# A graph network's first layer: a finished part of x1 is read one group of gathers sooner, its transpose and its finish stand earlier in their queues, and the last projection has a bank of its own

## The chip, the cores and the metric

The kernel runs on one core of one Trainium2 chip. The metric is the device time of one execution in microseconds (us), as the median of several runs. TensorE is PE, VectorE is DVE, ScalarE is ACT, GpSimd is POOL and SyncE is SP in what follows; "PEld" are PE's weight loads, and "SPq" is the queue from which SP issues transfers.

## What is computed

Two layers of a graph network over 12500 nodes of 128 features and 212500 edges (source, destination sorted, one of 16 relations). `segment_sum` adds what the edges bring to their destination node.

```python
# layer 0: relational, 16 relations from 8 bases
W = jnp.einsum('rb,bio->rio', w_comp, weight)
h = jnp.einsum('ni,rio->rno', x, W)
msg = h[etypes, src]
x1 = layernorm(x + segment_sum(msg, dst, N) + h_bias)
# layer 1: mean over the neighbours
agg = segment_sum(x1[src], dst, N) / maximum(deg, 1)
out = layernorm(x1 + x1 @ W_self + b_self + agg @ W_neigh)
```

## The kernel before, in words

**Gathers.** The edges are cut into chunks of 128 and groups of 8 chunks: 208 groups. For each chunk POOL issues one indirect DMA that gathers 128 rows. In the first layer's groups 0 to 19 a row is a node's x (lines 1640 and before). From group 20 (`PLAIN`) on a row is taken from a table (`x_x_rows` in the rows of the profile) of 256 columns: x, and beside it x1 or zeros (line 1644). So a gather of the first layer can bring a source's x1 for the second layer too, if that node's x1 has been finished and stored by then. The x1 of edges whose source was not ready is fetched in the second layer, by a "late" gather of its own (line 1671, `picked_mem`). The late edges are packed into chunks, and how many chunks there are is worked out ahead, from `front(h)`: the number of parts that half group h may read.

**Parts.** The nodes are finished in parts of 256 (`PART`), 49 of them. Part k needs the first `done_at(k)` groups: 6, 10, 14, 18, 23, 27, ... to 205, and 208 for the last. Since 17 edges go to 16 nodes or so, one part in four has five groups, the others four. Only parts 0 to 43 (`FRONT`) go into the table.

**The chain of a part.** With d = `done_at(k)`, the last gather that part k needs is the last one of group d-1. Behind it come: the sums of that group on PE (line 2257), a copy on ACT (1723), the projection on PE through the 8 bases (2297, `project`), 16 or 20 additions into the totals on DVE (1909, `add_sums`), a copy of the part on ACT (1701, `stage_part`), its transpose on PE (2225, `turn_part`), x + sums and the statistics on DVE (1771 to 1791, `part_done`), the normalisation on ACT (1694), and on SP the store into the table (1531), the store into x1_rows (1533) and that of the degrees (1524). POOL waits for the landing of the store into the table (semaphores `laid1`) ahead of the first gather of the half group from which on the part may be read.

**What sets the order.** Every engine has one queue, written out by a Python loop over the groups g, and works through it in order. PE's loop for g: every fourth group the relations' weights for groups to come (2244, `scale_by_relation`, which waits for DVE's coefficients); the sums of the first half, with those for the second layer from group 20 on (2257, 2269); the transpose of a part, if g = d+1; the sums of the second half; in odd groups a count (2277); the projection, if g = d-1. DVE's loop for g: in even groups the additions of a pair's windows (1896, `add_pair_windows`, which wait for 2277); the sums of a finished run of groups, if g = d (1909); `part_done`, if g = d+1; one-hots of the relations, if g is 1 above a multiple of four (1857); and the coefficients of group g+2 (1864, 1870, `scale`), which in odd groups end with a count (1877).

**Line numbers** are those of the kernel before. In the rows of an instruction order the kernel after the change is 3 lines further down.

Of the kernel before, what the change touches and what calls it, by code (L numbers as in the profile page):

```python
# [22 lines left out]
ALU = mybir.AluOpType  # L23
# [7 lines left out]
SPAN = 21  # L31
# [8 lines left out]
TPP = 2  # L40
PART = TPP * P
PLAIN = 20
READABLE = 7
RUN = 5
HELD = 2
FRONT = 44
# [11 lines left out]
def gnn_kernel(nc, x_in, src, dst, etype, weight, w_comp, h_bias, w_neigh, w_self, b_self, x1_rows, out):  # L58
# [42 lines left out]
    def done_at(k):  # L101
        return groups if k == last_part else (17 * (k + 1) + 2 * per_group - 1) // per_group

    def readable(h):
        return per_group * (max(h - READABLE, 2) // 2 - 1)

    def front(h):
        return 0 if h < 2 * PLAIN else min(FRONT, readable(h) // 17)

    assert per_group % 2 == 0 and all((readable(h) * 3856) >> 16 == readable(h) // 17 for h in range(2 * groups))  # L110
    assert all(2 * done_at(front(h) - 1) + READABLE <= h < 2 * done_at(front(h)) + READABLE
               for h in range(2 * PLAIN, 2 * groups) if front(h) < FRONT)
# [64 lines left out]
    with ctx:  # L177
# [176 lines left out]
        tps = [pb(f"tps{i}", [P, TPH, P]) for i in range(2)]  # L354
# [163 lines left out]
        with nc.Block(no_gpsimd_drain=True) as block:  # L518
# [75 lines left out]
            def _(dve):  # L594
# [42 lines left out]
                dve.wait_ge(s_dl, 6)  # L637
                nc.vector.tensor_scalar(half_v[:, :], half_i[:, :], -float(READABLE), 2.0, ALU.add, ALU.max).then_inc(s_dl, 1)
                nc.vector.tensor_scalar(picked_later, count_i[:, 0:etiles], float(PLAIN), None,
# [562 lines left out]
        with nc.If(in_order):  # L1202
# [52 lines left out]
            runs = []  # L1255
# [5 lines left out]
            run_of = {g: r for r, (r0, r1, k, first) in enumerate(runs) for g in range(r0, r1)}  # L1261
# [4 lines left out]
            turned_at = {done_at(k) + 1: k for k in range(all_parts)}  # L1266
            out_at = dict(turned_at)
# [3 lines left out]
            assert runs[0][1] == 2 and done_at(0) == 6 and done_at(1) == 10  # L1271


            ybank1 = tps[1][:, :, :].rearrange("p t e -> p (t e)")
            windows = [y[:, 0:2 * 2 * DUOS * SPAN].rearrange("p (k w n) -> p k w n", k=2, w=2 * DUOS) for y in ybank]

            def sums_col(g):
# [39 lines left out]

            def windows_of(g):
                return windows[g // 2 % 2][:, :, g % 2 * DUOS:(g % 2 + 1) * DUOS]

            def kept_at(g):
                return g - runs[run_of[g]][0]
# [42 lines left out]
            for k in range(all_quads):  # L1365
                last = quad_done_at(k) - 1
                if last < first_packed:
                    last += HELD
                else:
                    q, h = unit_of(last - first_packed)  # L1370
                    last = group_of(first_col[q] + sum(piece(q, h)) - 1)
# [89 lines left out]
            with nc.Block(no_gpsimd_drain=True) as block:  # L1461
# [302 lines left out]
                def _(dve):  # L1764
# [29 lines left out]
                    def part_done(k):  # L1794
                        if k >= 2:
                            dve.wait_ge(stored1[k % 2], stores(k - 2))
                            if k - 2 < FRONT:
                                dve.wait_ge(laid1[k % 2], 16 * (k // 2))
                        add_windows(n1, k, tps[1])
                        after(dve, n1.zeroed, 2 * (k - 1))  # L1800
                        quad_stats(n1, k)
                        quad_factors(n1, k)
# [96 lines left out]
                    def add_sums(g):  # L1899

                        starts = starts_of(g)
                        dve.wait_ge(w1.y_done, run_of[g] + 1)
                        after(dve, w1.group_added, g)
                        for c in range(duos_of(g)):
                            target = mem[:, bass.ds(starts[c] + SHIFT, SPAN)]
                            y0 = sums_col(g) + c * SPAN
                            if c:
                                dve.wait_ge(w1.rmw, g * (DUOS - 1) + c)
                            add = nc.vector.tensor_tensor(target, target, ybank1[:, y0:y0 + SPAN], ALU.add)  # L1909
                            add.then_inc(w1.rmw if c < duos_of(g) - 1 else w1.group_added, 1)  # L1910

                    def mark_early():
# [39 lines left out]
                    nc.vector.memset(mem[:, nodes_p:nodes_p + 2 * SHIFT], 0.0).then_inc(marked, 1)  # L1952
                    dve.wait_ge(marked, 1)
                    for g in range(groups + 6):
                        if g % 2 == 0 and 2 <= g <= groups:
                            add_pair_windows(g - 2)
                            add_pair_windows(g - 1)
                        if g in run_ends:
                            for e in range(*runs[run_ends[g]][0:2]):
                                add_sums(e)  # L1960
                        if g in out_at:
                            part_done(out_at[g])
                        if g % HALF == 1 and g // HALF + 1 < 2 * bodies:
                            relations_onehot(g // HALF + 1)
                        if g + 2 < groups:
                            scale(g + 2)
                        if g == PLAIN - UNROLL:
                            mark_early()
                        if g == PLAIN + UNROLL:
                            mark_held()  # L1970
# [247 lines left out]
                def _(pe):  # L2218
# [3 lines left out]
                    def turn_part(k):  # L2222
                        pe.wait_ge(n1.staged, k + 1)
                        for j in range(part_tiles(k)):
                            last = nc.tensor.transpose(tps[1][:, j, :], stage[:, j, :], ident[:, :])
                        last.then_inc(n1.product, 1)
# [13 lines left out]
                    def scale_by_relation(m):  # L2240
                        after(pe, w1.a_ready, m * HALF)
                        pe.wait_ge(w1.eoh_ready, m + 1)
                        for q in range(HALF):
                            last = nc.tensor.matmul(wcp[:, m % 2, q, :], eoh[:, m % 2, q, :],  # L2244
                                                    wc_blk[:, :, :].rearrange("p c b -> p (c b)"), start=True, stop=True)
                        last.then_inc(w1.wc_ready, 1)
# [4 lines left out]
                    def sum_half(g, h):  # L2251
                        if h == 0:
                            after(pe, w1.z_copied, g - 1)
                            pe.wait_ge(w1.a_ready, g + 1)
                        rows_arrived(w1, g, h)
                        for c in half_of(g, h):
                            last = nc.tensor.matmul(zwins[g % 2][:, c // HALF, c % HALF // 2], slot_rows(g, c), a[:, g % 4, c],  # L2257
                                                    start=(c % 2 == 0), stop=(c % 2 == 1 or c == real_chunks(g) - 1))
                        if h:
                            last.then_inc(w1.z_done, 1)  # L2260
# [20 lines left out]
                    def project(r):  # L2281

                        r0, r1, k, first = runs[r]
                        pe.wait_ge(w1.z_copied, r1)
                        if first:
                            after(pe, n1.added, k)
                        else:
                            pe.wait_ge(w1.group_added, r0)
                        if r == 1:
                            pe.wait_ge(s_loopc, len(quads) - 1)  # L2290
                        if r == 2:
                            pe.wait_ge(s_loopc, len(quads))
                        duos = (r1 - r0) * DUOS if r1 < groups else (last_group - r0) * DUOS + duos_of(last_group)
                        kept = zsb[:, 0:r1 - r0].rearrange("p u w b n -> p (u w) b n")
                        y0 = sums_col(r0)
                        for b in range(n_bases):
                            last = nc.tensor.matmul(ybank1[:, y0:y0 + duos * SPAN].rearrange("p (w n) -> p w n", n=SPAN),  # L2297
                                                    wb[:, b, :], kept[:, 0:duos, b, :],
                                                    start=(b == 0), stop=(b == n_bases - 1))
                        last.then_inc(w1.y_done, 1)  # L2300

                    scale_by_relation(0)
                    for g in range(groups):
                        if g % HALF == 2 and g // HALF + 1 < 2 * bodies:
                            scale_by_relation(g // HALF + 1)
                        sum_half(g, 0)
                        early_half(g, 0)
                        if g in turned_at:
                            turn_part(turned_at[g])
                        sum_half(g, 1)  # L2310
                        early_half(g, 1)
                        if g % 2:
                            count_pair(g // 2)
                        if g + 1 in run_ends:
                            project(run_ends[g + 1])
                        if g in loops_at:
                            turn_loops(loops_at[g])
# [134 lines left out]
        with nc.Else():  # L2452
# [3 lines left out]
            w, n = Sweep("_g"), Norm("_g")  # L2456
# [243 lines left out]
```

## Time and profile before

| | |
|---|---|
| median of 3 runs | 3185.05 us (3184.51 to 3190.93) |
| the profiled execution, its own time | 3189.88 us |
| its span, first to last instruction | 3188.5 us |
| POOL, busy | 2391.8 us in 2528 instructions |
| PE, busy | 2287.2 us |
| DVE, busy | 1557.9 us |
| ACT, busy | 334.1 us |
| 16 DMA engines, mean busy share | 4 tenths in the first layer, 2 in the second |

How to read it: busy time is the sum of an engine's instructions. POOL's instructions here are almost all gathers, and each is followed by about 0.3 us of issue, which counts as idle.

### The profile page before, as it was taken

The page shows a single profiled execution, that of the slowest core. Times are in us where ns is not written, and L with a number is a line of the kernel's source. Part 1 is how long each engine was busy: PE and PEld are TensorE (multiplying, and loading weights), DVE is VectorE, ACT ScalarE, POOL GpSimd, SP SyncE. Part 2 cuts the span into 40 slices and gives each one's busy share as a digit, 9 for nine tenths or more (in the row PEclk, how much of TensorE's full clock was granted, in tenths as well). Part 3 has the DMA queues.
Part 4 walks back from the last instruction along what each step waited for, and adds up shares of the span by engine and source line. Part 5 has one row for each costly group of instructions (what it writes and reads, how often), then busy time and mean ns, then how long its engine had stood idle before and what let it go on. Part 6 is the DMA issues. An engine that isn't in the chain of part 4 may idle for free. (4 is left out here: it accounts for less than half of the span.)

```text
span 3188.5 us, 36471 instructions
## 1 busy us (share of the span) xinstructions
PE 2287.2 (72%) x11654; PEld 2071.9 (65%) x11654; DVE 1557.9 (49%) x4527; ACT 334.1 (10%) x668; POOL 2391.8 (75%) x2528
## 2 busy tenths in 40 slices
PE   2678888888888888888888888864555555555455
PEld 1567777777777778887777887854444444444444
DVE  6453343334333333344333333346677777777345
ACT  2111111111111111111111111100000000000011
POOL 7777777777777777777777777777777777777775
PEclk9876666676666665567666666665565556566576
DMA  4944444444444344444444444332222222222323
GB/s 117 330 129 122 121 121 121 116 122 121 122 125 122 115 122 120 120 120 122 126 120 118 120 122 120 112 83 53 63 68 68 63 63 70 67 73 70 92 80 79
DMA packets 257565, 345.54 MB, mean 108 GB/s; under 512 B 47072, under 2 KB 190021, under 8 KB 257366
## 3 DMA queue, kind: packets, MB, share of 16 engines
q0 software_dynamic: 104528, 263.42, 29.7%
q1 hardware_dynamic: 127398, 66.86, 7.2%
q10 hardware_dynamic: 25440, 12.85, 1.3%
q8 instruction: 95, 1.56, 0.2%
q14 instruction: 104, 0.85, 0.1%
HBM read 311.40 MB, written 44.38 MB: 112 GB/s over the span
## 5 line engine op out<-in xcount | busy, mean ns | idle before, releaser
L1644 POOL DMA_INDIRECT rows<-x_x_rows,src_t x1501 | 1425.3, 950 | 459.7 <-issue 455.7
L2257 PE MATMUL zps<-acc,rows 128*128 128x168 f32 x3322 | 833.0, 415 | 206.5 <-DMA rows<-x_x_rows,src_t 188.4
L2257 PEld LDWEIGHTS zps<-acc,rows 128*128 128x128 f32 x3322 | 715.2, 266 | 238.6 <-DMA rows<-x_x_rows,src_t 122.4
L1671 POOL DMA_INDIRECT rows<-x_rows,picked_mem x695 | 657.6, 946 | 211.8 <-issue 211.5
L2379 PE MATMUL zps<-acc,rows 128*128 128x128 f32 x1390 | 323.2, 406 | 406.9 <-DMA rows<-x_rows,picked_mem 394.0
L2269 PEld LDWEIGHTS yps<-oh,rows 128*128 128x128 f32 x3002 | 579.0, 278 | 0.0
L2379 PEld LDWEIGHTS zps<-acc,rows 128*128 128x128 f32 x1390 | 278.8, 298 | 441.9 <-DMA rows<-x_rows,picked_mem 273.8
L2269 PE MATMUL yps<-oh,rows 128*128 128x21 f32 x3002 | 537.1, 322 | 0.0
L1896 DVE TENSOR_TENSOR acc<-acc,yps 128x42 f32 (+1 forms) x831 | 163.1, 196 | 592.4 <-PE yps L2277 460.4
L1909 DVE TENSOR_TENSOR acc<-acc,tps 128x21 f32 x831 | 146.9, 177 | 540.2 <-PE tps L2297 379.3
L2297 PE MATMUL tps<-acc,picked_mem 128*128 128x336 f32 (+3 forms) x816 | 340.8, 585 | 27.5 <-ACT acc L1723 27.5
L1870 DVE TENSOR_TENSOR acc<-oh,tps 128x1344 f32<-128x1344 f32 x208 | 323.2, 1554 | 29.3 <-PE tps L2244 1.8
L1723 ACT COPY acc<-zps 128x672 f32<-128x672 f32 x208 | 148.4, 714 | 1399.4 <-PE zps L2257 1380.6
L2297 PEld LDWEIGHTS tps<-acc,picked_mem 128*128 128x128 f32 x816 | 199.0, 254 | 146.7 <-issue 90.5
L2109 DVE TENSOR_TENSOR acc<-place_b,tps 128x1024 bf16<-128x1024 bf16 x190 | 230.1, 1211 | 0.0
L2023 DVE TENSOR_TENSOR acc<-acc,zps 128x128 f32 (+1 forms) x448 | 119.9, 268 | 224.7 <-PE zps L2379 139.7
L1671 POOL DMA_INDIRECT rows<-x_rows,src_t x144 | 136.6, 948 | 49.1 <-issue 43.6
L2244 PE MATMUL tps<-wc_blk,acc 128*128 128x64 f32 x416 | 88.8, 386 | 73.3 <-DVE acc L1870 61.4
L2244 PEld LDWEIGHTS tps<-wc_blk,acc 128*128 128x128 f32 x416 | 83.9, 296 | 79.3 <-DVE acc L1870 64.7
L2372 PE MATMUL zps<-oh,rows 128*128 128x21 f32 x320 | 73.8, 380 | 85.5 <-DMA rows<-x_rows,src_t 85.5
L1640 POOL DMA_INDIRECT rows<-in_x_dram,src_t x112 | 107.3, 958 | 34.1 <-issue 33.8
L2372 PEld LDWEIGHTS zps<-oh,rows 128*128 128x128 f32 x320 | 70.2, 325 | 89.7 <-DMA rows<-x_rows,src_t 53.4
(295 smaller groups left out, 1527.6 us busy)
## 6 DMA issues: line engine op xcount, KB each, us to landing
rows<-x_x_rows,src_t POOLq DMA_INDIRECT x1501, 2.7
erep<-in_edge_type_dram SPq DMA_DIRECT2D x207, 64.0 KB
x_x_rows<-zrow ACTq DMA_DIRECT2D x20, 576.0 KB, 3.6
x_x_rows<-in_x_dram SPq DMA_DIRECT2D x20, 576.0 KB
rows<-x_rows,picked_mem POOLq DMA_INDIRECT x695, 2.5
x_rows<-xout SPq DMA_DIRECT2D x49, 128.0 KB
xin<-in_x_dram SPq DMA_DIRECT2D x48, 128.0 KB
out_dram<-xout SPq DMA_DIRECT2D x24, 256.0 KB, 2.4
```

The lines of the kernel that those rows point to most:

```text
L1644: gather = pool.indirect_dma_start(out=wide_rows[:, g % WIDE_SLOTS, c, :], out_offset=None, in_=table, in_offset=bass.IndirectOffsetOnAxis ...
L1671: pool.indirect_dma_start(out=rows[:, j % SLOTS, c, :], out_offset=None, in_=x1_rows[0:n_nodes, :], in_offset=bass.IndirectOffsetOnAxis(ap ...
L1723: nc.scalar.copy(zsb[:, kept_at(g)].rearrange("p (h w) b n -> p h (w b n)", h=2), zduos[g % 2]).then_inc(w1.z_copied, 1)
L1870: nc.vector.tensor_tensor(a[:, g % 4], oh1[:, g % 6].unsqueeze(2).to_broadcast([P, CPG, n_bases, SPAN]), wcp[:, m % 2, g % HALF, :].rearra ...
L1896: add = nc.vector.tensor_tensor(target, target, windows_of(g)[:, first:2, c, :], ALU.add)
L1909: add = nc.vector.tensor_tensor(target, target, ybank1[:, y0:y0 + SPAN], ALU.add)
L2109: nc.vector.tensor_tensor(to_lane[:, t % UNROLL], place_b[:, 0, at].unsqueeze(2).to_broadcast([P, CPG, P]), lanes_p.unsqueeze(1).to_broadc ...
L2244: last = nc.tensor.matmul(wcp[:, m % 2, q, :], eoh[:, m % 2, q, :], wc_blk[:, :, :].rearrange("p c b -> p (c b)"), start=True, stop=True)
L2257: last = nc.tensor.matmul(zwins[g % 2][:, c // HALF, c % HALF // 2], slot_rows(g, c), a[:, g % 4, c], start=(c % 2 == 0), stop=(c % 2 == 1 ...
L2269: last = nc.tensor.matmul(windows_of(g)[:, 0, c // 2], wide_rows[:, g % WIDE_SLOTS, c, d:2 * d], oh1[:, g % 6, c], start=(c % 2 == 0), sto ...
L2297: last = nc.tensor.matmul(ybank1[:, y0:y0 + duos * SPAN].rearrange("p (w n) -> p w n", n=SPAN), wb[:, b, :], kept[:, 0:duos, b, :], start= ...
L2379: last = nc.tensor.matmul(sums_of(j, c0, P), rows[:, j % SLOTS, c, :], oh2[:, j % 4, c, :], start=(c == c0), stop=(c == c0 + n - 1))
```

## The change

Four edits. `READABLE` goes from 7 to 5 half groups: part k may be read from half group 2d+5 on where it was 2d+7, with d = `done_at(k)`, and the planner counts the late gathers by that. PE turns a part ahead of group d+1's sums, not between their halves. DVE finishes a part ahead of a pair's additions, not behind them. The last projection writes into bank `tps[0]`, which holds the relations' coefficients until then, and no longer waits for the additions of the run before it.

```diff
-READABLE = 7
+READABLE = 5
...
-            ybank1 = tps[1][:, :, :].rearrange("p t e -> p (t e)")
+            ybanks = [t[:, :, :].rearrange("p t e -> p (t e)") for t in tps]
...
+            def bank_of(r):
+                return ybanks[0] if r == len(runs) - 1 else ybanks[1]
...
                     for g in range(groups + 6):
+                        if g in out_at:
+                            part_done(out_at[g])
                         if g % 2 == 0 and 2 <= g <= groups:
                             add_pair_windows(g - 2)
                             add_pair_windows(g - 1)
                         if g in run_ends:
                             for e in range(*runs[run_ends[g]][0:2]):
                                 add_sums(e)
-                        if g in out_at:
-                            part_done(out_at[g])
...
                         if first:
                             after(pe, n1.added, k)
-                        else:
+                        elif r == 1:
                             pe.wait_ge(w1.group_added, r0)
...
+                        if g in turned_at:
+                            turn_part(turned_at[g])
                         sum_half(g, 0)
                         early_half(g, 0)
-                        if g in turned_at:
-                            turn_part(turned_at[g])
                         sum_half(g, 1)
```

On POOL, from the first gather out of the table on (group 20), with the semaphores that each waits for; `laid1` are the stores into the table, of even and of odd parts. Before:

```order
L1644 DMA rows<-x_x_rows,src_t 128x256 [waits laid1_1,table_in,laid1_0,late_seen,z_done_o1]
L1644 DMA rows<-x_x_rows,src_t 128x256 x7
L1644 DMA rows<-x_x_rows,src_t 128x256 [waits z_done_o1]
L1644 DMA rows<-x_x_rows,src_t 128x256 x3
L1644 DMA rows<-x_x_rows,src_t 128x256 [waits laid1_1]
```

After the change:

```order
L1647 DMA rows<-x_x_rows,src_t 128x256 [waits laid1_1,table_in,laid1_0,late_seen,z_done_o1]
L1647 DMA rows<-x_x_rows,src_t 128x256 x3
L1647 DMA rows<-x_x_rows,src_t 128x256 [waits laid1_1]
```

The wait for part 3 moved from the second half of group 21 to the second half of group 20: eight gathers sooner. Every later part's wait moved by eight gathers likewise. The late gathers at line 1671 become 688, from 695; no other number of gathers changes.

On DVE, around the finish of a part whose group d+1 is even; `xout` is the part's x + sums, line 1896 the pair's additions (eight of them, of which the last stands here). Before:

```order
L1896 ISA
L1896 TENSOR_TENSOR acc<-acc,yps 128x2x21
L1771 TENSOR_TENSOR xout<-xin,tps 128x256
L1777 BN_STATS stats<-xout 128x6 x2
L1782 BN_AGGR mv<-stats 128x2 x2
L1789 RECIPROCAL rstd<-std 128x2
L1791 SCALAR_TENSOR_TENSOR shift<-mv,rstd 128x2
L1864 TENSOR_TENSOR oh<-rel_t,lane 128x168
```

After the change:

```order
L1880 TENSOR_TENSOR counts_mem<-oh 128x168
L1774 TENSOR_TENSOR xout<-xin,tps 128x256
L1780 BN_STATS stats<-xout 128x6 x2
L1785 BN_AGGR mv<-stats 128x2 x2
L1792 RECIPROCAL rstd<-std 128x2
L1794 SCALAR_TENSOR_TENSOR shift<-mv,rstd 128x2
L1884 TENSOR_LOAD base
L1899 ISA
L1899 TENSOR_TENSOR acc<-acc,yps 128x2x21
```

The finish now stands ahead of the eight additions, straight behind the counts. Where d+1 is odd there are no additions between, and DVE's order is what it was.

On PE, around the transpose of a part where d is 1 above a multiple of four; line 2244 is `scale_by_relation`, 2257 and 2269 are the sums of a half, 2225 is the transpose. Before:

```order
L2277 MATMUL yps<-counts_mem,ones_b 128x168
L2244 MATMUL tps<-wc_blk,acc 128x64 x4
L2257 MATMUL zps<-acc,rows 128x168 x4
L2269 MATMUL yps<-oh,rows 128x21 x4
L2225 MATMUL tps<-ident,stage 128x128 x2
L2257 MATMUL zps<-acc,rows 128x168 x4
```

After the change:

```order
L2280 MATMUL yps<-counts_mem,ones_b 128x168
L2247 MATMUL tps<-wc_blk,acc 128x64 x4
L2228 MATMUL tps<-ident,stage 128x128 x2
L2260 MATMUL zps<-acc,rows 128x168 x4
L2272 MATMUL yps<-oh,rows 128x21 x4
```

The transpose moved ahead of the eight matmuls of one half, and stays behind `scale_by_relation`.

## Rows read from the trace of the kernel before

**Rows 1.** Page of the profile: POOL's costliest group.
```profile
L1644 POOL DMA_INDIRECT rows<-x_x_rows,src_t x1501 | 1425.3, 950 | 459.7 <-issue 455.7
```
**Rows 2.** Waits on POOL: us in total, times, longest.
```profile
POOL rows L1671 <- DMA x_rows<-xout: 5.5, 1, 5.5
...
POOL rows L1644 <- DMA x_x_rows<-xout: 3.4, 3, 1.8
```
**Rows 3.** Line 1531, all 44 stores: ns min/median/max, first and last start.
```profile
L1531 SPq DMA_DIRECT2D x_x_rows<-xout x44: 359/360/382, 134.0 to 1919.9; - x44
```
**Rows 4.** Timeline of part 25: start us, us, what, count [idle before].
```profile
1130.32 0.95 POOL L1644 DMA_INDIRECT rows<-x_x_rows,src_t  x1 [0.30 <-issue]
...
1148.51 1.14 DVE L1909 TENSOR_TENSOR acc<-acc,tps 128x21 f32 x4 [0.41 <-DVE acc L1909]
...
1150.02 1.55 DVE L1870 TENSOR_TENSOR acc<-oh,tps 128x1344 f32<-128x1344 f32 x1
...
1151.49 0.42 DVE L1771 TENSOR_TENSOR xout<-xin,tps 128x256 f32<-128x256 f32 x1
...
1154.55 0.36 SPq L1531 DMA_DIRECT2D x_x_rows<-xout  x1
...
1166.70 0.95 POOL L1644 DMA_INDIRECT rows<-x_x_rows,src_t  x1 [0.30 <-issue]
```
**Rows 5.** Timeline of part 22.
```profile
999.88 0.95 POOL L1644 DMA_INDIRECT rows<-x_x_rows,src_t  x1 [0.30 <-issue]
...
1021.67 0.33 DVE L1877 TENSOR_TENSOR counts_mem<-oh 128x168 bf16<-128x168 f32 x1
...
1023.49 1.19 DVE L1896 TENSOR_TENSOR acc<-acc,yps 128x42 f32 x4 [0.38 <-DVE acc L1896]
...
1024.68 0.42 DVE L1771 TENSOR_TENSOR xout<-xin,tps 128x256 f32<-128x256 f32 x1
...
1027.75 0.36 SPq L1531 DMA_DIRECT2D x_x_rows<-xout  x1
```
**Rows 6.** Timeline of part 30.
```profile
1342.73 0.95 POOL L1644 DMA_INDIRECT rows<-x_x_rows,src_t  x1 [0.30 <-issue]
...
1366.86 1.97 PE L2244 MATMUL tps<-wc_blk,acc 128*128 128x64 f32 x8 [4.29 <-DVE acc L1870]
...
1372.53 0.67 PE L2225 MATMUL tps<-ident,stage 128*128 128x128 f32 x2
...
1376.48 0.36 SPq L1531 DMA_DIRECT2D x_x_rows<-xout  x1
...
1379.06 0.95 POOL L1644 DMA_INDIRECT rows<-x_x_rows,src_t  x1 [0.30 <-issue]
```
**Rows 7.** Timeline of part 8, which has five groups.
```profile
408.10 0.95 POOL L1644 DMA_INDIRECT rows<-x_x_rows,src_t  x1 [0.30 <-issue]
...
436.39 0.37 SPq L1531 DMA_DIRECT2D x_x_rows<-xout  x1
```
**Rows 8.** Timeline: stores of parts 12 and 29, and the gathers behind them.
```profile
612.79 0.36 SPq L1531 DMA_DIRECT2D x_x_rows<-xout  x1
...
615.00 0.95 POOL L1644 DMA_INDIRECT rows<-x_x_rows,src_t  x1 [0.31 <-DMA x_x_rows<-xout]
...
1335.52 0.36 SPq L1531 DMA_DIRECT2D x_x_rows<-xout  x1
...
1338.99 0.94 POOL L1644 DMA_INDIRECT rows<-x_x_rows,src_t  x1 [1.75 <-DMA x_x_rows<-xout]
```
**Rows 9.** Timeline of PE: projections of parts 22 and 23.
```profile
1007.15 6.74 PE L2297 MATMUL tps<-acc,picked_mem 128*128 128x336 f32 x16
...
1044.95 4.79 PE L2297 MATMUL tps<-acc,picked_mem 128*128 128x336 f32 x16
```
**Rows 10.** Timeline at the end of the first layer.
```profile
2095.16 1.19 DVE L1896 TENSOR_TENSOR acc<-acc,yps 128x42 f32 x4 [0.38 <-DVE acc L1896]
...
2118.79 0.94 POOL L1671 DMA_INDIRECT rows<-x_rows,src_t  x1 [5.54 <-DMA x_rows<-xout]
```

More of the change, by code:

```diff
@@ L1908, in add_sums @@
                                 dve.wait_ge(w1.rmw, g * (DUOS - 1) + c)
-                            add = nc.vector.tensor_tensor(target, target, ybank1[:, y0:y0 + SPAN], ALU.add)
+                            add = nc.vector.tensor_tensor(target, target, bank_of(run_of[g])[:, y0:y0 + SPAN], ALU.add)
                             add.then_inc(w1.rmw if c < duos_of(g) - 1 else w1.group_added, 1)
@@ L2296, in project @@
                         for b in range(n_bases):
-                            last = nc.tensor.matmul(ybank1[:, y0:y0 + duos * SPAN].rearrange("p (w n) -> p w n", n=SPAN),
+                            last = nc.tensor.matmul(bank_of(r)[:, y0:y0 + duos * SPAN].rearrange("p (w n) -> p w n", n=SPAN),
                                                     wb[:, b, :], kept[:, 0:duos, b, :],
```

## The prediction

> **What bounds the kernel now.** I read the page first: POOL's gathers lead the list, and every one of the 1501 that read the table took 0.95 us and had 0.3 us of issue ahead of it [rows 1]. Then POOL's waits: beside the issue there are only 5.5 us once, between the layers, and 3.4 us in three waits for a store into the table [rows 2]. So POOL goes from gather to gather without a pause, and the time is the number of its gathers times their pace. The pace: 29 gathers lie between the first and the last gather of [rows 4], 36.38 us, or 1.254 us each. Two things can move the time: fewer gathers, and new waits on POOL. The change does the first by risking the second, so the question is how early a part's store lands, against the gather that waits for it.
>
> **The chain of a part, measured from its last gather.** Call G the start of the last gather that a part needs. Part 25, one of the quickest: the last additions end at 1149.65, 19.3 us behind G; DVE then builds the coefficients of a group ahead until 1151.57; the sum with x starts at 1151.49; the store is issued at 1154.55, which is G + 24.2 [rows 4]. POOL's first gather that waits for it stood at G + 36.4, so it had 12 us to spare. I took the same two times, G and the start of line 1531, for parts 4 to 43, of the 44 stores [rows 3]. They fall into three classes, by d, the number of groups that the part needs.
>
> A: d even, 20 parts. 15 with four groups lie between G + 24.2 and G + 25.4, mean 24.7; 5 with five groups, whose projection and additions are longer, between 26.4 and 28.3 (part 8: 28.3 [rows 7]), mean 27.5.
>
> B: d three above a multiple of four, 12 parts. 7 with four groups, mean 27.7 (part 22: 27.9 [rows 5]); 3 with five, mean 30.4; 2 are exceptions at 24.7 and 25.0.
>
> C: d one above a multiple of four, 8 parts. 6 with four groups between 31.3 and 34.6 (part 30: 33.8 [rows 6]), 2 with five at 34.2 and 33.6.
>
> **From store to release.** Where POOL did wait, it went on 3.47 us behind the start of the store (part 29); part 12 was released after at most 2.21 us [rows 8]. So the landing costs 2.2 to 3.5 us. Part 30's gather started on time, 2.6 us behind the store [rows 6]. I take 2.5.
>
> The Trainium skill (DMA: Bandwidth & Descriptors, Anatomy of one DMA) gives some 2.0 us fixed plus the bytes over 436 GB/s, for a DMA of POOL's kind; for 128 KB an estimate of 2.3 us. By that the waits below would be 38 times 0.2, or 8 us, smaller in all. It adds that completion can be surprisingly late where the target is HBM, and the 3.47 us agrees.
>
> **Edit 1, READABLE from 7 to 5.** Seven late gathers fewer (695 to 688) at 1.254 us: -8.8 us. But each gate moves eight gathers ahead, from G + 36.4 to G + 26.3 (21 gathers). With 2.5 us for the landing, a store must be issued by G + 23.8 or POOL waits. No part of before makes that. Left as they are, the 40 parts would make POOL wait for some 158 us. What the moved steps give back decides.
>
> **Edit 2, the transpose ahead of the group's sums.** In class A it gains nothing: the transpose waits for ACT's copy, which follows the last additions, and the next step on DVE stands behind the coefficients anyway [rows 4]. In class B likewise. In class C PE was held by `scale_by_relation`, which ended at 1368.83 (1366.86 + 1.97), and the transpose came at 1372.53 behind one half's sums: 3.7 us [rows 6]. The sums leave that place, but `scale_by_relation` stays ahead of the transpose, and its coefficients stand behind the additions on DVE. So class C gains 3.7 us at PE's low clock, some 3 at the higher: 30.2 for the two of five groups. Three of the six of four groups also began late, by 2 to 3 us, because PE was behind; POOL's new waits let it catch up, so I give those three another 2.5: mean 28.1. The price of the edit: PE now stands at the transpose while rows of group d+1 have landed, up to 5 us in runs of five groups. Whether that delays the next part is a rival below; I take nothing, since the next part's G is four groups (40 us) away and each half's work of 4.3 us fits into 5.0 us of gathers.
>
> **Edit 3, the finish ahead of the pair's additions.** Only class B has them between: DVE is free at 1022.00 and starts the sum with x at 1024.68, so 2.7 us are gained [rows 5]. Its stores come to 24.9 for four groups, 27.7 for five. The additions themselves come 2 us later, and nobody waits for them: PE needs their bank two groups on.
>
> **Edit 4, the last projection's bank.** Between the layers POOL waits 5.5 us, of which 0.3 are issue [rows 10]. The last but one part's finish stands behind a pair's additions there too (they end at 2096.35), and ACT takes up the next copy behind it. That chain shortens by some 2.3 us; the bank alone gives little, since the projection waited for the copy of its own sums as long as for the additions. I take -2.3; bounds 0 and -5.2. POOL's sixteen held gathers (20 us) cover the rest.
>
> **The sum of POOL's waits**, each being store + 2.5 - 26.3:
> class A: 15 x 0.9 + 5 x 3.7 = 32;
> class B: 7 x 1.1 + 3 x 3.9 + 2 x 0 = 19;
> class C: 6 x 4.3 + 2 x 6.4 = 39;
> part 3, whose gate is now the first it meets: 1.
> Together 91 us. Of these the three waits of before are worth 2.5 already (3.4 less 0.9 of issue). So 3189.9 + 91 - 2.5 - 8.8 - 2.3 = 3267 us for an execution like the profiled one; that stood 4.8 us above the median of the runs shown (3189.88 against 3185.05), which gives 3262 us, 2.4% slower. With 2.2 us for the landing the waits are 80, with 3.5 us 129.
>
> **Rivals.** Within 0.2% (6 us) a measurement can't tell this kernel from no change.
>
> 1. The waits, as worked out: 3225 to 3300, chance 0.78.
>
> 2. The other side: the chain runs at PE's high clock. Part 23's projection took 4.79 us where part 22's took 6.74 [rows 9], and its store came at G + 24.7 only because the transpose stood behind a half's sums. If every chain were like that, the stores would come 3 to 4 us sooner: classes A and B would meet G + 23.8, class C would cost under 5 us, and the time would be about 3185 - 8.8 - 2.3 + 5 = 3179. It decides from where the average store stands 3 us nearer to G. Against it: part 22's 6.74 us lie between 4.79 and twice that, so its projection began at the low level (1.2 GHz) and ended at the high one (2.4 GHz); 38 of the 40 chains are like it, and a POOL that waits leaves PE emptier, not fuller. The Trainium skill (TensorE: Matmul & The Clock Gate, What's actually happening) has the clock low by default and released by activity, and the 6.74 us agree. Chance 0.05 for faster, and 0.04 for a mixture that lands within 0.2%.
>
> 3. The transposes hold PE back, and the next chains start late. Parts 29 to 31 show it: a PE that was behind began the projection 2 to 3 us later. One more us in 38 parts costs 38 us: 3300; with the landing at its upper bound 3338. Chance 0.11.
>
> 4. The moved steps give nothing at all and POOL waits the 158 us: 3185 + 158 - 2.5 - 8.8 = 3332. For it there is only that stores might wait for something that I don't see on SP; against it, SP issued each store within 1 us of the normalisation. Chance 0.02.
>
> **The numbers.** Faster 0.05, same 0.04, slower 0.91. The range takes in the lower bound of the landing with some help from the clock (3225) and rival 3 (3305).
>
> **What the profile after would show.** POOL's waits for the store into the table: about 38, some 90 us, longest 6 to 8 us, those of class C largest. The table's gathers at the same pace. Stores at G + 24 to 25 for class A as before, 25 for B, 28 to 30 for C. 688 late gathers. The wait between the layers 3 us. The second layer otherwise shorter by 9 us. I am wrong if the additions of a part end clearly before G + 19, or if POOL's gates don't stand 21 gathers behind G.

## The result: 2.1% slower, and the profile after

| | before | after |
|---|---|---|
| median of 6 runs | 3184.78 us (3182.78 to 3190.93) | 3254.40 us (3245.23 to 3261.47) |
| ratio | | 1.021, 95% interval 1.0197 to 1.0223 |
| profiled execution, its own time | 3189.88 us | 3255.15 us |
| its span | 3188.5 us | 3253.7 us |

3262 us was forecast, with 3225 to 3305 as the range. POOL's waits in the changed kernel, to be laid beside [rows 2] (waiter, what it waited for, us in total, times, longest):

```profile
POOL rows L1647 <- issue: 446.5, 1466, 0.3
...
POOL rows L1647 <- DMA x_x_rows<-xout: 88.6, 33, 6.4
...
POOL rows L1674 <- DMA x_rows<-xout: 4.3, 1, 4.3
```

Three waits for the table have become 33, and 3.4 us have become 88.6. Each includes the 0.3 us of issue that every gather has, so the loss is 88.6 - 33 x 0.3 = 78.7 us. The late gathers, from the page of the profile after:

```profile
L1674 POOL DMA_INDIRECT rows<-x_rows,picked_mem x688 | 651.1, 946 | 209.6 <-issue 209.3
```

688, each (651.1 + 209.6) / 688 = 1.251 us. The balance of the two spans closes: 78.7 us of waits in place of 2.5 give +76.2, seven late gathers fewer give -8.8, and the wait between the layers fell from 5.5 to 4.3, -1.2. That is +66.2; the spans differ by 65.2.

Three parts show where the waits arise (timelines after the change: start us, us, what, [idle before]). Part 14, class C:

```profile
684.64 0.95 POOL L1647 DMA_INDIRECT rows<-x_x_rows,src_t  x1 [0.30 <-issue]
...
703.75 1.13 DVE L1912 TENSOR_TENSOR acc<-acc,tps 128x21 f32 x4 [0.42 <-DVE acc L1912]
...
707.28 1.97 PE L2247 MATMUL tps<-wc_blk,acc 128*128 128x64 f32 x8 [4.30 <-DVE acc L1873]
...
709.04 0.63 PE L2228 MATMUL tps<-ident,stage 128*128 128x128 f32 x2
...
709.88 0.42 DVE L1774 TENSOR_TENSOR xout<-xin,tps 128x256 f32<-128x256 f32 x1 [2.37 <-PE tps L2228]
...
712.98 0.36 SPq L1534 DMA_DIRECT2D x_x_rows<-xout  x1
...
715.08 0.94 POOL L1647 DMA_INDIRECT rows<-x_x_rows,src_t  x1 [4.48 <-DMA x_x_rows<-xout]
```

The first row is G, the last gather that the part needs. PE waits 4.3 us for DVE's coefficients (the releaser in the row at 707.28), and only behind the relations' weights comes the transpose, at G + 24.4. The store is issued at G + 28.3, and POOL goes on 2.1 us behind it, 4.2 us later than it could have. Part 25 is of class A, where DVE's order is as before and where the transpose waits for ACT's copy in either order on PE:

```profile
1173.12 0.94 POOL L1647 DMA_INDIRECT rows<-x_x_rows,src_t  x1 [0.30 <-issue]
...
1198.16 0.36 SPq L1534 DMA_DIRECT2D x_x_rows<-xout  x1
...
1200.44 0.94 POOL L1647 DMA_INDIRECT rows<-x_x_rows,src_t  x1 [1.36 <-DMA x_x_rows<-xout]
```

The store at G + 25.0, 0.8 us later than in [rows 4], misses a gate that needs it by G + 24. And part 22, class B, one of five parts that met the gate with more than 2.5 us to spare:

```profile
1040.11 0.99 POOL L1647 DMA_INDIRECT rows<-x_x_rows,src_t  x1 [0.30 <-issue]
...
1045.16 4.79 PE L2300 MATMUL tps<-acc,picked_mem 128*128 128x336 f32 x16
...
1056.38 0.44 PE L2228 MATMUL tps<-ident,stage 128*128 128x128 f32 x2 [1.14 <-ACT stage L1704]
...
1061.04 0.36 SPq L1534 DMA_DIRECT2D x_x_rows<-xout  x1
...
1066.40 0.95 POOL L1647 DMA_INDIRECT rows<-x_x_rows,src_t  x1 [0.30 <-issue]
```

Its projection began at G + 5.05 and ran at the high clock throughout (4.79 us against 6.74 in [rows 9]); the transpose came at G + 16.3 and the store at G + 20.9. What PE was granted while part 22's projection ran, and at the start of part 25's (stretch and its length, then busy time of each engine; the third number from the end is the granted clock):

```profile
1045.00:1050.00 5.00, 4.99 (x20) 3.38 (x20) 0.00 (x0) 0.71 (x3) 3.79 (x4) 1.00 0.36 107
...
1180.00:1183.00 3.00, 3.00 (x8) 1.88 (x7) 1.39 (x7) 0.00 (x0) 2.20 (x3) 0.50 0.36 113
```

### The profile page after: what moved, and what is told of

Its sections match the earlier page's. It is cut to its first block and busy times, and to the rows that moved or that the text cites. A ratio compares the mean times of both kernels' runs of the same rounds, so it can differ in the third digit from the quotient of the medians.

```text
span 3253.7 us, 36430 instructions
## 1 busy us (share of the span) xinstructions
PE 2328.9 (72%) x11640; PEld 2119.8 (65%) x11640; DVE 1558.3 (48%) x4523; ACT 338.3 (10%) x668; POOL 2385.4 (73%) x2521
## 5 line engine op out<-in xcount | busy, mean ns | idle before, releaser
L2260 PE MATMUL zps<-acc,rows 128*128 128x168 f32 x3322 | 865.8, 428 | 179.0 <-DMA rows<-x_x_rows,src_t 175.1
L2260 PEld LDWEIGHTS zps<-acc,rows 128*128 128x128 f32 x3322 | 746.6, 277 | 207.1 <-DMA rows<-x_x_rows,src_t 117.2
L1674 POOL DMA_INDIRECT rows<-x_rows,picked_mem x688 | 651.1, 946 | 209.6 <-issue 209.3
L2272 PEld LDWEIGHTS yps<-oh,rows 128*128 128x128 f32 x3002 | 598.6, 286 | 0.0
L2382 PEld LDWEIGHTS zps<-acc,rows 128*128 128x128 f32 x1376 | 278.9, 301 | 431.2 <-DMA rows<-x_rows,picked_mem 269.6
L2272 PE MATMUL yps<-oh,rows 128*128 128x21 f32 x3002 | 553.2, 328 | 0.0
L2300 PE MATMUL tps<-acc,picked_mem 128*128 128x336 f32 (+3 forms) x816 | 333.2, 574 | 21.5 <-ACT acc L1726 21.4
```

Source lines behind the costliest of these rows:

```text
L1674: pool.indirect_dma_start(out=rows[:, j % SLOTS, c, :], out_offset=None, in_=x1_rows[0:n_nodes, :], in_offset=bass.IndirectOffsetOnAxis(ap ...
L2272: last = nc.tensor.matmul(windows_of(g)[:, 0, c // 2], wide_rows[:, g % WIDE_SLOTS, c, d:2 * d], oh1[:, g % 6, c], start=(c % 2 == 0), sto ...
L2300: last = nc.tensor.matmul(bank_of(r)[:, y0:y0 + duos * SPAN].rearrange("p (w n) -> p w n", n=SPAN), wb[:, b, :], kept[:, 0:duos, b, :], st ...
L2382: last = nc.tensor.matmul(sums_of(j, c0, P), rows[:, j % SLOTS, c, :], oh2[:, j % 4, c, :], start=(c == c0), stop=(c == c0 + n - 1))
```

## The experiments

The theory: each part makes POOL wait for store + landing less the distance of its gate (26.3 us at READABLE 5, 31.3 at 6, 36.4 at 7), and this wait goes into the time one for one. All ratios are to the kernel before on the same chip. Waits are from the one profiled execution of each kernel; "net" means less the 0.3 us of issue in each.

**READABLE 5 alone.**

```diff
-READABLE = 7
+READABLE = 5
```

> Only READABLE goes from 7 to 5; the transpose, the finish and the last projection's bank stay as before. Theory (each part makes POOL wait for store + landing - 26.3 us behind its last gather, one for one in the time): with the stores of before and a landing of 2.2 us the 41 waits come to 139 us, less some 6 for chains at the high clock: 133 us; 3185 + 133 - 2.5 - 8.8 = 3307 us. Rival (the moved steps were worth nothing, the waits come from elsewhere): as the changed kernel, 3254 us.

Measured: 3309.58 us, ratio 1.0377 (1.0358 to 1.0396).

```profile
POOL rows L1644 <- DMA x_x_rows<-xout: 147.1, 41, 10.7
```

All 41 gates waited, 134.8 us net. The forecast of 133 us from the stores of before holds, and the rival is out: the moved steps together are worth some 55 us.

**Each moved step alone.** First the transpose:

```diff
-READABLE = 7
+READABLE = 5
...
+                        if g in turned_at:
+                            turn_part(turned_at[g])
                         sum_half(g, 0)
                         early_half(g, 0)
-                        if g in turned_at:
-                            turn_part(turned_at[g])
```

> READABLE 5 and the transpose ahead of the group's sums; the finish behind the pair's additions and the last projection's bank as before. Theory: only the 8 parts of class C gain, 3.7 us each: some 29 us less than with nothing moved, 3278 us. Rival (PE held at the transpose delays later chains): little or nothing gained, about 3300 us, and projections that start later than 6.9 us behind the last gather.

Measured: 3283.98 us, ratio 1.0304 (1.0275 to 1.0333), waits 114.5 us in 36. Then the finish:

```diff
-READABLE = 7
+READABLE = 5
...
+                        if g in out_at:
+                            part_done(out_at[g])
                         if g % 2 == 0 and 2 <= g <= groups:
...
-                        if g in out_at:
-                            part_done(out_at[g])
```

> READABLE 5 and the finish ahead of the pair's additions; the transpose between the halves and the bank as before. Theory: only class B gains, 2.7 us in each of 10 to 12 parts: some 29 us less than with nothing moved, 3278 us; class C stays with stores at 31 to 34 us. Rival (the finish was never held by the additions): 3307 us.

Measured: 3291.58 us, ratio 1.0327 (1.0307 to 1.0347), waits 129.5 us in 41. Sorted by class, POOL's net waits (each less 0.3 us) in us are:

| kernel | class A (20 parts) | B (12) | C (8) | part 3 | all |
|---|---|---|---|---|---|
| READABLE 5 alone | 33.0 | 32.0 | 65.4 | 4.4 | 134.8 |
| with the transpose | 31.7 | 29.6 | 39.3 | 3.1 | 103.7 |
| with the finish | 32.4 | 16.5 | 67.3 | 1.0 | 117.2 |
| with both (the change) | 29.5 | 8.8 | 38.0 | 2.3 | 78.7 |

The transpose alone takes 26 us off class C (forecast 29) and 2.4 off class B. The finish alone takes 15.5 us off class B, where 29 were forecast, and nothing off C. Class A gains from neither. The two times forecast, 3278 us each, were missed by 6 and by 14 us. The 29 counted stores of class B as late as in the trace of before; with READABLE 5 alone its five-group parts already stored at 26.7 on average, not 30.4, so less was there to be saved: all three began at the high clock (projection at G + 5.0 to 5.2), as did three with four groups.

Together the two steps take 23.2 us off class B, more than the 17.9 that they take off apart. Part of that can be chance, since six, six, five and seven chains began at the high clock in the four kernels of the table; another part shows in those chains themselves. With the finish alone their transpose still stands behind a half's sums. Part 21, whose G is 1016.13 there:

```profile
1037.74 0.67 PE L2225 MATMUL tps<-ident,stage 128*128 128x128 f32 x2
1038.61 0.42 DVE L1771 TENSOR_TENSOR xout<-xin,tps 128x256 f32<-128x256 f32 x1 [4.56 <-PE tps L2225]
```

DVE was free and waited 4.56 us for it; the store came at G + 25.55. With both steps the transpose of such a chain comes at G + 16.2 and the store at G + 20.9, which meets the gate.

**The transpose ahead of the relations' weights too**, on the changed kernel.

```diff
-                        if g % HALF == 2 and g // HALF + 1 < 2 * bodies:
-                            scale_by_relation(g // HALF + 1)
                         if g in turned_at:
                             turn_part(turned_at[g])
+                        if g % HALF == 2 and g // HALF + 1 < 2 * bodies:
+                            scale_by_relation(g // HALF + 1)
```

> The changed kernel with the transpose also ahead of the relations' weights (scale_by_relation). Theory: class C's transpose then follows ACT's copy at once, and the next bound is DVE's coefficients, some 2.9 us behind the additions: stores at 26 instead of 28.5 us, 8 parts x 2.3 = 18 us less, 3236 us. Rival (the transposes hold PE back, and its weights and sums come late): no gain or slower than 3254 us.

Measured: 3227.70 us, ratio 1.0124 (1.0108 to 1.0141), waits 66.2 us in 34. Part 14 again:

```profile
678.37 0.95 POOL L1647 DMA_INDIRECT rows<-x_x_rows,src_t  x1 [0.30 <-issue]
...
698.26 0.44 PE L2228 MATMUL tps<-ident,stage 128*128 128x128 f32 x2 [2.39 <-ACT stage L1704]
...
698.67 1.55 DVE L1873 TENSOR_TENSOR acc<-oh,tps 128x1344 f32<-128x1344 f32 x1
...
700.28 1.97 PE L2247 MATMUL tps<-wc_blk,acc 128*128 128x64 f32 x8 [1.58 <-DVE acc L1873]
...
700.38 0.41 DVE L1774 TENSOR_TENSOR xout<-xin,tps 128x256 f32<-128x256 f32 x1
...
703.47 0.36 SPq L1534 DMA_DIRECT2D x_x_rows<-xout  x1
```

The transpose is at G + 19.9 (was 24.4) and the store at G + 25.1 (was 28.3). The next bound is DVE's coefficients, as expected: x + sums starts 0.2 us behind them. Class C's waits fell from 38.0 to 16.2 us. The time fell by 26.7 us where 18 were forecast: 21.8 in class C, and 4.0 because POOL did not wait between the layers in this execution, which the edit doesn't explain (see the bank alone, below). In part 14 the relations' weights lose nothing: they still wait for the coefficients, 1.58 us.

**READABLE 7 with all else changed.**

```diff
-READABLE = 5
+READABLE = 7
```

> READABLE back at 7, the other three edits as in the changed kernel. Theory: stores at 20 to 30 us against a gate at 36.4 us, so no wait for the table: -2.5 us, and -1.2 us between the layers as in the changed kernel's trace; 3181 us against 3185, 0.1%. Rival (the moved steps cost something of their own, hidden in the 88.6 us): slower than before.

Measured: 3185.39 us, ratio 0.9994 (0.9985 to 1.0003), no wait for the table. The 3181 us forecast (0.1% less) lies within the interval, and so does no change: without the earlier reading the other edits neither gain nor lose anything that can be measured. So the whole loss is the earlier gate's. But this trace shows PE late: 14 of 40 projections began more than 7.6 us behind G, against 3 before and none in the changed kernel.

**Who makes PE late.** READABLE 7, finish and bank as changed, and the transpose back between the halves (the edit is against the kernel with READABLE 7 and all else):

```diff
-                        if g in turned_at:
-                            turn_part(turned_at[g])
                         sum_half(g, 0)
                         early_half(g, 0)
+                        if g in turned_at:
+                            turn_part(turned_at[g])
```

> READABLE 7, the finish ahead of the pair's additions and the last projection's bank, but the transpose between the halves as before. With all edits at READABLE 7, 14 of 40 projections began more than 7.6 us behind the last gather, up to 11.9 us; before, 3 did. Theory (PE stands at the transpose while rows have landed, and is late at the next part): about 3 late projections again, parts 29 to 31. Rival (the later pair additions do it): 14 stay late. The time says little, POOL has 6 us to spare either way: 3181 to 3186 us.

Measured: 3188.18 us, ratio 1.0001 (0.9990 to 1.0012), and five late projections (parts 13, 29, 30, 31, 32). The time is 2 us above the range forecast; the kernel before took 3186.25 us on that chip. POOL did wait for the table here, 4.5 us net in six waits, all in class C, whose four-group stores came at 33.1 us on average, as before: with the transpose first it had not waited at all. Part 15's last gather and its projection with the transpose first:

```profile
699.02 0.94 POOL L1647 DMA_INDIRECT rows<-x_x_rows,src_t  x1 [0.30 <-issue]
...
710.10 6.86 PE L2300 MATMUL tps<-acc,picked_mem 128*128 128x336 f32 x16
```

and with the transpose between the halves:

```profile
700.10 0.95 POOL L1647 DMA_INDIRECT rows<-x_x_rows,src_t  x1 [0.30 <-issue]
...
706.83 6.92 PE L2300 MATMUL tps<-acc,picked_mem 128*128 128x336 f32 x16
```

11.1 us against 6.7 us behind G. So the transpose first goes with a PE that is held back, as the third rival of the prediction said (14 late projections against 5, one execution each). In the five kernels with READABLE 5, where POOL waits at most gates, no projection was late. At READABLE 7, where the gate leaves room, the lateness cost nothing that can be measured.

**READABLE 6**, all else as changed, and then with the transpose ahead of the relations' weights too, by the same edit as above. At 6 the gate falls on the first gather of a group, which also waits until PE has read the rows that its buffer held; some of a wait counted here could be that.

```diff
-READABLE = 5
+READABLE = 6
```

> The changed kernel with READABLE 6: the gate stands 25 gathers, 31.3 us, behind a part's last gather. Theory: four late gathers fewer than before (-5.0 us), -2.5 and -1.2 us as at 7, and waits only for the five-group parts 12 and 28 (some 1 us each) and, if PE falls behind again, for parts 29 to 31 (some 2 us each): 3 to 8 us. Sum 3179 to 3185 us. Rival (a wait of its own with every gate): more than 3190 us.

Measured: 3184.50 us, ratio 0.9996 (0.9987 to 1.0005), waits 8.0 us in 11, 4.7 net. Six projections were late. The forecast for the waits and for the time held, and the time can't be told from the kernel before's. (The two spans differ by 7.6 us, but 5.2 of that is the wait between the layers, which this execution didn't have.)

> READABLE 6, and the transpose also ahead of the relations' weights. Theory: class C's stores at 26 to 28 us, all under 29.1, so no wait for the table: 3185 - 5.0 - 2.5 - 1.2 = 3176 us, 0.27% faster than before. Rival: as the kernel with READABLE 6 and the weights first, 3179 to 3185 us, or slower if PE is held back.

Measured: 3178.79 us, ratio 0.9976 (0.9967 to 0.9985), waits 4.9 us in 12, 1.3 net, where none were forecast. This version beats both kernels: by 0.24% the one before, and by 2.3% the changed one, as worked out from the two ratios. Nine projections were still late.

**READABLE 6, transpose first in class C alone.**

```diff
+                        if g in turned_at and g % HALF == 2:
+                            turn_part(turned_at[g])
                         if g % HALF == 2 and g // HALF + 1 < 2 * bodies:
                             scale_by_relation(g // HALF + 1)
-                        if g in turned_at:
-                            turn_part(turned_at[g])
                         sum_half(g, 0)
                         early_half(g, 0)
+                        if g in turned_at and g % HALF != 2:
+                            turn_part(turned_at[g])
```

> READABLE 6; the transpose ahead of the relations' weights in class C only, between the halves as before in classes A and B; finish and bank as in the changed kernel. Theory: C's stores at 25 to 28 us, fewer than 9 late projections, waits for the table under 1.3 us, 3176 to 3179 us. Rival (the holding in classes A and B is harmless): the same projections late as with the transpose first everywhere, and the same time.

Measured: 3180.64 us, ratio 0.9981 (0.9972 to 0.9990): one late projection (part 29), waits 2.6 us net. The forecasts of under 1.3 us and of 3176 to 3179 us were both missed. The waits are two, at parts 29 and 32. Their stores, at G + 28.2 and 27.7, would have met the gate with a landing of 2.5 us, but POOL went on only 4.4 and 4.9 us behind them. The time can't be told from that of the version before it. Of the holding of PE little was left, and that was not worth anything measurable here.

**The bank alone**, on the kernel before.

```diff
-                        else:
+                        elif r == 1:
                             pe.wait_ge(w1.group_added, r0)
...
-                            last = nc.tensor.matmul(ybank1[:, y0:y0 + duos * SPAN].rearrange("p (w n) -> p w n", n=SPAN),
+                            last = nc.tensor.matmul(bank_of(r)[:, y0:y0 + duos * SPAN].rearrange("p (w n) -> p w n", n=SPAN),
...
```

> The kernel before with the last projection's bank alone. Theory: that projection waits for ACT's copy of its own sums anyway, so nothing moves: the wait between the layers 4 to 5.5 us as before, 3185 us. Rival (the bank is what shortened that wait in the changed kernel): 1 to 2.5 us less wait.

Measured: 3184.96 us, ratio 1.0003 (0.9992 to 1.0015). The time stayed, but in the profiled execution POOL did not wait between the layers at all:

```profile
2110.25 0.94 POOL L1658 DMA_INDIRECT rows<-x_rows,held_idx  x1 [0.32 <-issue]
...
2111.50 0.94 POOL L1674 DMA_INDIRECT rows<-x_rows,src_t  x1 [0.30 <-issue]
```

Neither theory nor rival fits that. Without the bank edit the wait was 5.5, 5.9 and 5.6 us in three kernels, and absent in the kernel with the finish alone; with it 4.3, 4.6 and 3.7 us in three, absent in four and all but absent (0.5 us) in one. So the bank does not decide it. Up to the last projection this kernel's queues are those of the kernel before, and yet the two traces differ ahead of it: six chains began at the high clock where two did before. So part of what a trace shows changes from one execution to the next, whatever the edit.

**The balance over all runs.** From before's span of 3188.5 us, its 2.5 us of net waits and its 5.2 us between the layers (net), each kernel's span should follow from its own waits and its late gathers at 1.25 us. Waits and spans in us:

| kernel | net waits | between the layers | late gathers | worked out | measured |
|---|---|---|---|---|---|
| READABLE 5 alone | 134.8 | 5.6 | 688 | 3312.4 | 3310.8 |
| with the transpose | 103.7 | 5.3 | 688 | 3281.0 | 3279.6 |
| with the finish | 117.2 | 0 | 688 | 3289.2 | 3287.4 |
| the change | 78.7 | 4.0 | 688 | 3254.7 | 3253.7 |
| transpose ahead of the weights | 56.0 | 0 | 688 | 3228.0 | 3226.5 |
| READABLE 6, all else | 4.7 | 0 | 691 | 3180.5 | 3180.9 |
| READABLE 6, transpose first | 1.3 | 3.5 | 691 | 3180.6 | 3180.0 |
| READABLE 6, transpose first in C alone | 2.6 | 0.2 | 691 | 3178.6 | 3179.2 |
| READABLE 7, all else | 0 | 4.3 | 695 | 3185.1 | 3185.4 |
| READABLE 7, transpose between the halves | 4.5 | 0 | 695 | 3185.3 | 3185.5 |
| the bank alone | 1.2 | 0 | 695 | 3182.0 | 3181.8 |

The largest miss over the eleven kernels is 1.8 us. The time of this kernel is POOL's gathers plus POOL's waits.

## Why the prediction was right, step by step

**The sum.** For an execution like the profiled one it gave 3267 us, and that one took 3255.15: 12 us too much. The waits were 91 us forecast and 78.7 measured; of the 12.3 between them 10 are class B's. The figure of 3262 us is nearer the median, 3254.40, by luck: the prediction took off 4.8 us because the execution profiled before stood that far above its median, and the one profiled after stood only 0.8 above its own. Of the signs named, "some 90 us" was meant net: it is to be laid beside 78.7, not beside the 88.6 of the row.

**The bound and the gate.** Right. Every wait of a part stands at the 21st gather behind G, and goes into the time one for one, as the balance shows.

**The landing, 2.5 us.** Right: 2.1 to 3.6 us over the 32 waits that were longer than an issue, mean 2.46. It clusters at 2.1, with a tail. With 2.1 us for each of them POOL would have waited an estimated 11 us less.

**The seven late gathers, -8.8 us.** Right.

**The transpose: nothing in A and B, 3.7 us in C.** Right for A and C. C's waits were forecast at 39 us and came to 38.0; A's at 32 and came to 29.5. That POOL's waits let PE catch up held too: no late projection remained. For B it holds only of chains that begin at the low clock; a chain at the high clock is held by the transpose once the finish has moved (part 21, above). The paragraph on edit 2 leaves that out; the sum ("2 x 0") and the second rival take it in.

**The finish: 2.7 us in class B.** This is the term that was mis-sized: B's waits were forecast at 19 us and came to 8.8. The forecast took two of its twelve chains to begin at PE's high clock, as before. Seven did (parts 5, 20, 21, 22, 36, 37, 39), all of class B, with projections that began 5.0 to 5.1 us behind G; all of them came through without a wait, but for part 20's 0.6 us. The two with five groups, at 3.9 us each in the forecast, account for 7 of the 10 us. That is the second rival, in one class of three. The change need not be what brought them: READABLE 5 alone had six such chains, and so had the bank alone, whose queues are the same as those of the kernel before through all of these parts, where two had begun so. Between those two executions no edit decides it, and what does was not tried. With two such chains, both of four groups, class B would have waited some 9 us longer, an estimate from what its chains at the low clock did wait: 1.4 us on average with four groups, 2.65 us with five.

**The last projection's bank and the end of the layer, -2.3 us.** Small and unsettled: -1.2 us in the profile. The wait varies between none and 5.9 us with and without the edit. Over the twelve traces it goes with how early the projection of the part before the last one runs. Where that began 14.6 to 16.5 us ahead of the first held gather POOL waited 3.7 to 5.9 us (six traces); where it began 19.9 to 21.5 us ahead, POOL did not wait (five); in the last it began 15.7 ahead and the wait was 0.5. The projection and the first held gather in the kernel before, 14.9 us apart, and then with the bank alone, 21.5 us:

```profile
2078.71 6.85 PE L2297 MATMUL tps<-acc,picked_mem 128*128 128x336 f32 x16
...
2093.58 0.94 POOL L1655 DMA_INDIRECT rows<-x_rows,held_idx  x1 [0.30 <-issue]
```

```profile
2070.00 4.79 PE L2300 MATMUL tps<-acc,picked_mem 128*128 128x336 f32 x16
...
2091.53 0.94 POOL L1658 DMA_INDIRECT rows<-x_rows,held_idx  x1 [0.30 <-issue]
```

**The rivals.** The transposes that hold PE back exist (11.1 us against 6.7 us in part 15), but had no price at READABLE 5: none of the five kernels there has a late projection. That POOL's waits clear the arrears ahead of each next part is the likely reason. The case of stores that gain nothing is out: READABLE 5 alone has 134.8 us of waits, the change 78.7.

## What to carry to other kernels

Before a consumer reads a producer's result sooner, lay the distance of the gate beside the producer's chain for every instance, sorted by where it falls in the loop: here the mean mattered less than three classes with different things ahead of the transpose. Steps moved forward in a queue gain only where they were what the chain waited for, so ask of each what the next wait is: the transpose helped the 8 parts of class C, the finish the 12 of class B, the fastest of these only together with the transpose, and 20 parts gained from neither. And a bound engine with spare distance at its gate should spend only that much: half the step, with the one class mended that would miss it, was the version that won, by 0.24%.

## What was not expected of the hardware

A chain whose projection runs at the high clock (granted 1.00, 4.79 us) is 3 to 5 us shorter than its neighbours (store at G + 20.9 against some 25). Which chains do is not settled by the program: two of 40 in the kernel before, six in an execution whose queues were the same through those parts, seven in the changed kernel, though its mean granted clock was the lower (0.639 against 0.649). So one trace before can't say how many there will be after.

The landing of a 128 KB store, from its issue to the gather that waits for it, is at best 2.09 us. It was 3.6 us at worst in the changed kernel, and 4.9 us in one wait of the kernel with READABLE 6 and the transpose first in class C alone, where the last of the store's completion signals in the trace stands 4.15 us behind the issue.
